# An attention and expert layer on one core: PV copies one step later, a reordered projection stage, and the sigmoid taken through tanh

## The chip, the core and the metric

The kernel runs on one core of a Trainium2 chip. A core has five engines that work through their own instruction lists and meet only at semaphores: TensorE (PE) multiplies matrices into PSUM, VectorE (DVE) reduces and combines, ScalarE (ACT) evaluates functions and copies, GpSimd (POOL) takes elementwise work on the side, and SyncE (SP) issues most transfers. The metric is the device time of one execution in microseconds; the median of several runs is compared.

## The reference, cut to what matters

Four batches of 1024 tokens of width 128 go through a 16-head attention with rotary embedding, a layer norm, a feed-forward layer with a router, and a second layer norm.

```python
def _L0_attn_ref(input_embeds, Wq, bq, Wk, bk, Wv, bv, Wo, bo):
    q, k, v = (split_heads(q), split_heads(k), split_heads(v))
    q, k = _apply_rope(q, k)
    scores = jnp.einsum('bhqd,bhkd->bhqk', q, k) * scale
    attn = jax.nn.softmax(scores, axis=-1)
    out = jnp.einsum('bhqk,bhkd->bhqd', attn, v)
    return out @ Wo.T + bo
...
def _L0_ffn_ref(x, w12, w3, shared_w1, shared_w2, shared_w3, router_w, expert_bias):
    shared = jax.nn.silu(xf @ shared_w1.T) * (xf @ shared_w2.T) @ shared_w3.T
    scores = jax.nn.sigmoid(xf @ router_w.T)
    _, top_idx = jax.lax.top_k(scores + expert_bias, TOP_K)
    gates = scores * mask
    h = jax.nn.silu(h1) * h2 * gates[:, :, None]
    routed = jnp.einsum('teh,edh->td', h, w3)
    return (shared + routed).reshape(b, s, d)
x = _layernorm(x + _L0_attn_ref(x, ...))
x = _layernorm(x + _L0_ffn_ref(x, ...))
```

## The kernel before

All orders are written out by hand: each engine has one block of code, and semaphores are counted up.

**Attention (0 to about 700 us).** One group `g` is one head of one batch; there are 64. A group has 16 steps `s`, eight key tiles `kt` for each half of the queries. In a step PE computes one block of transposed scores (L454, 128 x 512, into one of the three banks of `pE`), ACT turns it into probabilities (L914), and PE multiplies these with V (`pv_mm`, L406, four short matmuls for each key tile, summed up in `pO`). The softmax needs each row's maximum ahead of time, so in every even step PE also computes one plain score tile of 128 x 1024 for the head that comes 13 tiles later (L378, two matmuls into one of the two buffers of `ring`), and DVE reduces it (`row_max`, L658, eight per group, counted by `u`; the tile of step `s` is reduced at `u` = s/2). Odd products share the banks of `pE`: two projections of q or k (L386) at steps 0 and 2, one of v (L392) at step 5, and a transposition of the maxima (L401) at step 8. ACT evacuates each of them in its turn.

The tables `PV_AT` and `PV_LATE` say at which `kt` the PV matmuls of a half stand: key tiles 0 and 1 at `kt` 5, 2 at 6, 3 and 4 at 7, and 5, 6, 7 in the next half at `kt` 0, 1, 2. When a half is complete, DVE copies `pO` out (`copy_out`, L666), after the reduction `u` = 4 for the first half and after `u` = 0 of the next group for the second. PV of the next half may start only when that copy is done. PE may write a score tile only when the tile before the last is reduced (`max_done`), and a bank of `pE` only when ACT is done with the entry three places earlier (`e_done`). Each exponential waits for its scores (`e_full`) and, from the ninth on, also for `pv_done`, since it writes over a probability tile that PV read.

**Projection (about 700 to 742 us).** Eight groups `G` of 512 tokens. PE multiplies the heads' outputs with Wo and adds the input (`b1_proj`, L531 to L536), DVE takes the moments (`b1_group`, L739, then L719 and L726), POOL the power -0.5 (L1052), DVE the shift (L733), ACT normalises (L942, four instructions); PE transposes the result (`x1_tr`, L545), DVE casts it to bf16 (`x1tb_evac`, L712), ACT copies it (`x1t_evac`, L936) and PE forms the router's logits (`router`, L555). PE's loop runs projection of G, transposition of G-2, router of G-3. DVE does the cast of G-3 after the moments of G.

**Feed-forward (about 742 us to the end).** For each group 12 blocks: PE multiplies up (`ffn_up`, L587, four matmuls into one of two buffers `H`), ACT takes Silu (L960), DVE the product (`up`, L761), PE multiplies down (L600), DVE sums (L778 to L790). While the first group is worked on, DVE also runs the 16 router steps (`route`), two per block for the first four blocks and one per block after that. The sigmoid is exp(-x) on ACT (L948) and, on DVE, an addition (L827) and a reciprocal (L829).

## Time and profile before

| | us |
|---|---|
| median of 3 runs (lowest, highest) | 940.6 (940.27, 941.42) |
| profiled execution, its own time | 938.28 |
| its span, first to last instruction | 936.4 |
| PE busy | 872.4 (93%) |
| DVE busy | 852.5 (91%) |
| ACT busy | 715.8 (76%) |
| POOL busy | 490.9 (52%) |

The profiled execution is 2.3 us shorter than the median of the timed runs, and 1.9 us of its own time lie outside the span. The busy shares are means over three stages of different kinds; in attention three engines are busy nearly all the time, in the projection none is.

### The profile page before, as it was taken

Reading aid. Unit: us, or ns where it says so; the run is one execution under the profiler, and the core shown is the slowest. Engines: PE = TensorE matmul, PEld = TensorE weight load, DVE = VectorE, ACT = ScalarE, POOL = GpSimd, SP = SyncE. Lnnn points to the kernel's source line nnn. Section 1 sums busy time; section 2 is a strip of 40 time slices with the busy share of each in tenths; the row PEclk is TensorE's granted clock in tenths of the full one; section 3 lists DMA queues with packets and bytes.
Section 4 is the critical chain, followed back from the end, with each engine's and each line's share of the span. In section 5 each row is a group of like instructions: output and inputs, shape, how many; then the busy total and the mean of one; then the engine's idle time right before and its main releaser. Section 6 shows DMA issues by size and latency. Waiting matters only on the chain.

```text
span 936.4 us, 22240 instructions
## 1 busy us (share of the span) xinstructions
PE 872.4 (93%) x8201; PEld 553.4 (59%) x8201; DVE 852.5 (91%) x1374; ACT 715.8 (76%) x1415; POOL 490.9 (52%) x336
## 2 busy tenths in 40 slices
PE   3899999999999999999999999999987699999995
PEld 1355555555555555555555555555556579999985
DVE  6999999999999999999999999999954489999997
ACT  2599999999999999999999999999983443333330
POOL 2786766777777666776777667777152100000000
PEclk9999999999999999999999999999999799999998
DMA  6343332322232332332232333222111000000000
GB/s 166 111 102 78 69 75 64 70 58 58 59 68 59 75 74 65 63 58 58 58 69 62 69 77 68 60 58 58 36 24 47 1 1 12 13 12 12 12 12 23
DMA packets 60541, 51.82 MB, mean 55 GB/s; under 512 B 42258, under 2 KB 46354, under 8 KB 60306
## 3 DMA queue, kind: packets, MB, share of 16 engines
q1 hardware_dynamic: 60434, 50.41, 24.2%
q8 instruction: 65, 1.06, 0.5%
q14 instruction: 42, 0.34, 0.1%
HBM read 6.08 MB, written 2.10 MB: 9 GB/s over the span
## 4 chain that ended last, share of the span: by engine, by line
PE 46%; issue 27%; DVE 16%; ACT 9%; DMA 1%; SPq 0%; POOL 0%; POOLq 0%; DVEq 0%; ACTq 0%
PE pE L454 17%; PE ring L378 16%; DVE nmax L658 11%; PE pO L406 9%; ACT prob L914 8%; DVE o_sum L666 3%; PE pE L386 1%; PE ring L531 1%; DVE stat L739 1%; PE pE L531 1%; PE pE L392 0%; DMA qk_aug<-qk_aug 0%; DMA xT<-in_xT 0%; PE pE L401 0%; ACT xT L942 0%
## 5 line engine op out<-in xcount | busy, mean ns | idle before, releaser
L658 DVE TENSOR_REDUCE nmax<-ring 128x1 bf16<-128x1024 f32 x512 | 604.0, 1214 | 5.6 <-PE ring L378 5.4
L914 ACT ACTIVATE prob<-pE 128x512 bf16<-128x512 f32 x1024 | 546.5, 615 | 32.8 <-PE pE L454 23.4
L454 PE MATMUL pE<-qk_aug 128*128 128x512 bf16 x1024 | 377.1, 382 | 9.3
L378 PE MATMUL ring<-qk_aug 128*128 128x512 bf16 x1024 | 306.4, 381 | 19.7 <-DMA qk_aug<-qk_rope 6.2
L406 PEld LDWEIGHTS pO<-vt,prob 128*128 128x128 bf16 x4096 | 215.9, 98 | 127.8 <-ACT prob L914 0.6
L406 PE MATMUL pO<-vt,prob 128*128 128x65 bf16 x4096 | 249.7, 193 | 0.4 <-ACT prob L914 0.4
L997 POOL TENSOR_TENSOR qk_rope<-qk_cos,qk_swap 128x1024 bf16<-128x1024 bf16 x62 | 131.5, 2121 | 163.2 <-DMA qk_aug<-qk_aug 136.0
L378 PEld LDWEIGHTS ring<-qk_aug 128*128 128x128 bf16 x1024 | 92.8, 97 | 99.8 <-DVE nmax L658 41.6
L985 POOL TENSOR_TENSOR qk_cos<-qk_raw,cos 128x1024 bf16<-128x1024 bf16 x62 | 131.5, 2122 | 26.1 <-ACT qk_raw L885 13.9
L990 POOL TENSOR_TENSOR qk_swap<-qk_swap,sin 128x1024 bf16<-128x1024 bf16 x62 | 131.6, 2123 | 7.4 <-DMA qk_swap<-qk_raw 7.4
L454 PEld LDWEIGHTS pE<-qk_aug 128*128 128x128 bf16 x1024 | 94.7, 97 | 64.7 <-ACT prob L914 39.1
L1052 POOL TENSOR_TENSOR rstd<-var,power 128x4 f32<-128x4 f32 x16 | 16.1, 1008 | 214.6 <-DVE var L726 192.0
L885 ACT ACTIVATE qk_raw<-pE,bcol 128x512 bf16<-128x512 f32 x120 | 83.3, 694 | 3.5 <-PE pE L386 0.6
L666 DVE COPY o_sum<-pO 128x260 f32<-128x260 f32 x128 | 54.7, 427 | 30.1 <-PE pO L406 23.8
L977 POOL TENSOR_TENSOR stage<-o_sum,recip 128x512 bf16<-128x512 f32 x64 | 66.8, 1044 | 29.1 <-DVE recip L670 29.1
L960 ACT ACTIVATE prob<-ring 128x512 f32<-128x512 f32 x48 | 28.7, 597 | 55.6 <-PE ring L587 55.6
L960 ACT ACTIVATE prob<-pE 128x512 f32<-128x512 f32 x48 | 28.7, 597 | 55.5 <-PE pE L587 50.6
L386 PE MATMUL pE<-xT,wqkv 128*128 128x512 bf16 x120 | 45.5, 379 | 0.1
L587 PE MATMUL pE<-x1T,w_hi 128*128 128x512 f32 x96 | 43.1, 449 | 0.8 <-DVE arena L761 0.4
L587 PE MATMUL ring<-x1T,w_hi 128*128 128x512 f32 x96 | 42.1, 439 | 0.5 <-DVE arena L761 0.5
L880 ACT ACTIVATE vt<-pE 128x512 bf16<-128x512 f32 x62 | 40.2, 649 | 0.0
L761 DVE TENSOR_TENSOR arena<-prob,pE 128x512 f32<-128x512 f32 x48 | 32.8, 683 | 6.9 <-ACT prob L960 5.5
(111 smaller groups left out, 777.0 us busy)
## 6 DMA issues: line engine op xcount, KB each, us to landing
qk_swap<-qk_raw SPq DMA_DIRECT2D x128, 128.0 KB, 2.3
qk_aug<-qk_rope SPq DMA_DIRECT2D x128, 128.0 KB, 2.4
out_dram<-arena SPq DMA_DIRECT2D x8, 256.0 KB, 2.3
raw_w<-in_w_upT SPq DMA_DIRECT2D x4, 384.0 KB, 3.6
qk_aug<-nmax_t SPq DMA_DIRECT2D x64, 2.0 KB
xtok<-in_xtok SPq DMA_DIRECT2D x1, 1024.0 KB
qk_aug<-qk_aug SPq DMA_DIRECT2D x62, 2.0 KB, 2.0
xT<-in_xT SPq DMA_DIRECT2D x1, 768.0 KB, 6.0
```

What stands on the lines that cost most here:

```text
L378: mm = pe.matmul(ring[:, r, half * 512:half * 512 + 512], q_aug[:, par, h, q * P:q * P + P], k_aug[:, par, h, half * 512:half * 512 + 512] ...
L406: mm = pe.matmul(o_view[:, q, :], prob[:, kt, q * P:q * P + P], vt[:, par, kt, h, :], start=(kt == 0 and q == 0), stop=(kt == KT - 1), ski ...
L454: pe.matmul(pE[:, at % SLOTS, :], k_aug[:, par, h, kt * P:kt * P + P], q_aug[:, par, h, qh * HALF:qh * HALF + HALF], start=True, stop=True ...
L587: mm = pe.matmul(H[c % 2][k], (w_hi, w_lo)[part][:, b, :], x1T[:, bass.ts(G, 512)], start=(part == 0), stop=(part == 1))
L658: dve.tensor_reduce(nmax[:, hp, q:q + 1], ring[:, r, :], AX.X, ALU.max, negate=True).then_inc(max_done, 1)
L666: dve.tensor_copy(o_sum[:, hp, 4 * half:4 * half + 4, :], o_view).then_inc(out_copied, 1)
L885: act.activation(qk_raw[:, k, half * 512:half * 512 + 512], pE[:, slot, :], ACT.Identity, bias=bcol[:, k:k + 1]).then_inc(e_done, 1)
L914: act.activation(prob[:, s % PBUF, :], pE[:, at % SLOTS, :], ACT.Exp, scale=SCALE).then_inc(e_done, 1)
L977: pool.tensor_tensor(to, o_sum[:, hp, :, 0:DH], recip[:, hp, :].unsqueeze(2).to_broadcast([P, KT, DH]), ALU.mult).then_inc(scaled, 1)
L985: pool.tensor_tensor(qk_cos[:, k, :], qk_raw[:, k, :], cos[:], ALU.mult).then_inc(cos_done[k], 1)
L990: pool.tensor_tensor(qk_swap[:, k, :], qk_swap[:, k, :], sin[:], ALU.mult).then_inc(sin_done[k], 1)
L997: pool.tensor_tensor(qk_rope[:, k, :], qk_cos[:, k, :], qk_swap[:, k, :], ALU.add).then_inc(rope_done[k], 1)
```

## The change

1. `PV_AT`: key tiles 0 and 1 move from `kt` 5 to `kt` 6, so that 12 short matmuls stand there; DVE's two copies per group and the reciprocal move behind one more reduction.
2. The exponential's wait for `pv_done` is dropped.
3. In the projection stage DVE casts G-2, not G-3, after the moments of G. `projected` has three buffers instead of four, `flipped` and `row_c` move to other banks of PSUM. PE's loop ends after the eighth projection, and the first two feed-forward blocks of group 0 stand between the last transpositions and routers.
4. The sigmoid is 0.5 tanh(x/2) + 0.5: `Tanh` on ACT, one multiply-add on DVE; the router has 15 steps, two per block for the first three blocks.
5. One small `Silu` on a tile that nobody reads stands ahead of the normalisations.

```diff
-PV_AT = {5: (0, 1), 6: (2,), 7: (3, 4)}
+PV_AT = {6: (0, 1, 2), 7: (3, 4)}
...
-        projected = [ring[:, 0, 0:512], ring[:, 0, 512:1024], ring[:, 1, 0:512], pE[:, 2, :]]
-        flipped = [ring[:, 1, 512:1024], pE[:, 0, :]]
-        row_c = pE[:, 1, 0:D]
+        projected = [ring[:, 0, 0:512], ring[:, 0, 512:1024], ring[:, 1, 0:512]]
+        flipped = [ring[:, 1, 512:1024], pE[:, 2, :]]
+        row_c = pO[:, 0:D]
...
-            for G in range(NG + 3):
-                if G < NG:
-                    b1_proj(G)
-                if 0 <= G - 2 < NG:
-                    x1_tr(G - 2)
-                if G >= 3:
-                    router(G - 3)
-            pe.wait_ge(w_split, 2)
-            pe.wait_ge(ld_w3, 16)
-            pe.wait_ge(x1t_r, NG)
-            pe.wait_ge(x1t_b, NG)
...
+            for G in range(NG):
+                b1_proj(G)
+                if G >= 2:
+                    x1_tr(G - 2)
+                if G >= 3:
+                    router(G - 3)
+            x1_tr(NG - 2)
+            router(NG - 3)
+            pe.wait_ge(w_split, 2)
+            pe.wait_ge(x1t_r, 1)
+            ffn_up(0, 0, True)
+            x1_tr(NG - 1)
+            router(NG - 2)
+            ffn_up(0, 1, True)
+            router(NG - 1)
+            pe.wait_ge(ld_w3, 16)
+            pe.wait_ge(x1t_r, NG)
+            pe.wait_ge(x1t_b, NG)
...
-                for c in range(NBLK):
+                for c in range(2 if first else 0, NBLK):
...
-                    if u == 0 and g:
+                    if u == 1 and g:
                         copy_out(g - 1, (g + 1) % 2, 1, False)
-                    if u == 1 and g:
+                    if u == 2 and g:
                         reciprocals(g - 1, (g + 1) % 2)
-                    if u == 4:
+                    if u == 5:
                         copy_out(g, g % 2, 0, g < 2)
...
-            for G in range(NG + 3):
+            for G in range(NG + 2):
...
-                if G >= 3:
-                    x1tb_evac(G - 3)
+                if G >= 2:
+                    x1tb_evac(G - 2)
...
-                    return dve.tensor_scalar(sig1, sig, 1.0, None, ALU.add)
+                    return dve.tensor_scalar(sig, sig1, 0.5, 0.5, ALU.mult, ALU.add)
...
-                    return dve.reciprocal(sig, sig1)
...
-            ROUTE_STEPS = 16
+            ROUTE_STEPS = 15
...
-                    if g * 16 + s >= PBUF:
-                        act.wait_ge(pv_done, g * 16 + s - PBUF + 1)
...
+            act.activation(warm[:], power[:], ACT.Silu)
...
-            act.activation(sig.rearrange("p t e -> p (t e)"), logits, ACT.Exp,
-                           scale=-1.0).then_inc(eneg_done, 1)
+            act.activation(sig1.rearrange("p t e -> p (t e)"), logits, ACT.Tanh,
+                           scale=0.5).then_inc(tanh_done, 1)
```

**PE, steps 4 to 7 of a group in the middle of attention**, from the second block of transposed scores of steps 3 and 4 to that of step 7; `pE` takes transposed scores and projections, `ring` the score tiles, `pO` PV. Before:

```order
L454 MATMUL pE<-qk_aug 128x512 x2
L378 MATMUL ring<-qk_aug 128x512 x2
L454 MATMUL pE<-qk_aug 128x512
L406 MATMUL pO<-vt,prob 128x65 x8
L392 MATMUL pE<-wqkv,xT 128x128 x4
L454 MATMUL pE<-qk_aug 128x512
L378 MATMUL ring<-qk_aug 128x512 x2
L406 MATMUL pO<-vt,prob 128x65 x4
L454 MATMUL pE<-qk_aug 128x512
L406 MATMUL pO<-vt,prob 128x65 x8
```

Now:

```order
L455 MATMUL pE<-qk_aug 128x512 x2
L379 MATMUL ring<-qk_aug 128x512 x2
L455 MATMUL pE<-qk_aug 128x512
L393 MATMUL pE<-wqkv,xT 128x128 x4
L455 MATMUL pE<-qk_aug 128x512
L379 MATMUL ring<-qk_aug 128x512 x2
L407 MATMUL pO<-vt,prob 128x65 x12
L455 MATMUL pE<-qk_aug 128x512
L407 MATMUL pO<-vt,prob 128x65 x8
```

Eight of the PV matmuls have moved from ahead of the projection of v and the block of step 6 to behind both. At steps 13 and 14 the same eight move behind one block and one score tile.

**DVE, the moments of the fourth and fifth group of the projection stage and the casts behind them** (`qk_cos` is the tile that the cast writes). Before:

```order
L739 BN_STATS stat<-pE 128x6 x4
L717 MEMSET spacer 128x1
L719 BN_AGGR mv<-stat 128x2 x4
L726 TENSOR_SCALAR var<-mv 128x4
L733 SCALAR_TENSOR_TENSOR shift<-mv,rstd 128x4
L712 CAST qk_cos<-ring 128x512
```

Now, from the third group on:

```order
L748 BN_STATS stat<-ring 128x6 x4
L726 MEMSET spacer 128x1
L728 BN_AGGR mv<-stat 128x2 x4
L735 TENSOR_SCALAR var<-mv 128x4
L742 SCALAR_TENSOR_TENSOR shift<-mv,rstd 128x4
L721 CAST qk_cos<-ring 128x512
L748 BN_STATS stat<-ring 128x6 x4
```

The first cast stands behind the third group's moments, before it stood behind the fourth's; every later one moves up by one group too.

**PE, from the last router in the loop to the third feed-forward block.** Before (the last two routers stand together):

```order
L545 MATMUL ring<-ident,xT 128x128 x4
L555 MATMUL pO<-rw,qk_cos 128x8 x12
L545 MATMUL pE<-ident,xT 128x128 x4
L555 MATMUL pO<-rw,qk_cos 128x8 x24
L587 MATMUL pE<-x1T,w_hi 128x512
L587 MATMUL pE<-x1T,w_lo 128x512
```

Now:

```order
L546 MATMUL ring<-ident,xT 128x128 x4
L556 MATMUL pO<-rw,qk_cos 128x8 x12
L572 MATMUL pE<-x1T,w_hi 128x512
L572 MATMUL pE<-x1T,w_lo 128x512
L572 MATMUL pE<-x1T,w_hi 128x512
L572 MATMUL pE<-x1T,w_lo 128x512
L546 MATMUL pE<-ident,xT 128x128 x4
L556 MATMUL pO<-rw,qk_cos 128x8 x12
L572 MATMUL ring<-x1T,w_hi 128x512
L572 MATMUL ring<-x1T,w_lo 128x512
L572 MATMUL ring<-x1T,w_hi 128x512
L572 MATMUL ring<-x1T,w_lo 128x512
```

One block of four matmuls stands ahead of the last transposition, and one ahead of the last router. On ACT the one table load after attention moves:

```order
L939 ACTIVATE crow<-pO 128x128
L941 ACT_TABLE_LOAD
L941 ACTIVATE warm<-power 128x4
L951 ACTIVATE xT<-ring,shift,rstd 128x128 x12
L945 ACTIVATE x1T<-ring 128x512
```

It stands ahead of the first normalisation; before it stood between the sigmoid's exponential and the first Silu.

## Rows read from the trace of the kernel before

**Rows 1.** Waits of the whole span: us in total, times, longest

```profile
PEld ring L378 <- DVE nmax L658: 41.6, 82, 1.4
```

**Rows 2.** DVE's timeline, copies of the first half, 57 groups: start, us, instruction

```profile
61.94 0.43 DVE L666 COPY o_sum<-pO 128x260 f32<-128x260 f32 x1
...
649.86 0.43 DVE L666 COPY o_sum<-pO 128x260 f32<-128x260 f32 x1
```

**Rows 3.** PE's timeline, one turn of a group from step 6 to step 6

```profile
310.66 0.39 PE L454 MATMUL pE<-qk_aug 128*128 128x512 bf16 x1
...
312.12 0.59 PE L378 MATMUL ring<-qk_aug 128*128 128x512 bf16 x2
...
313.34 0.59 PE L378 MATMUL ring<-qk_aug 128*128 128x512 bf16 x2
...
315.21 0.38 PE L454 MATMUL pE<-qk_aug 128*128 128x512 bf16 x1
315.71 0.61 PE L378 MATMUL ring<-qk_aug 128*128 128x512 bf16 x2
...
317.38 0.38 PE L386 MATMUL pE<-xT,wqkv 128*128 128x512 bf16 x1
...
321.14 0.39 PE L454 MATMUL pE<-qk_aug 128*128 128x512 bf16 x1
```

**Rows 4.** Chain that ended last, same stretch, the eight PV matmuls of a step

```profile
316.65 0.24 PE pO L406 x8
```

**Rows 5.** ACT's timeline, same turn; idle time before it and its releaser in brackets

```profile
316.75 1.08 ACT L914 ACTIVATE prob<-pE 128x512 bf16<-128x512 f32 x2 [0.32 <-PE pE L454]
317.88 0.69 ACT L885 ACTIVATE qk_raw<-pE,bcol 128x512 bf16<-128x512 f32 x1
```

**Rows 6.** DVE's timeline, the reduction of the score tile of step 8

```profile
312.75 1.23 DVE L658 TENSOR_REDUCE nmax<-ring 128x1 bf16<-128x1024 f32 x1
```

**Rows 7.** PE's timeline in the projection stage, fourth group

```profile
709.73 0.61 PE L531 MATMUL pE<-wo,arena 128*128 128x128 bf16 x8
...
711.96 0.39 PE L545 MATMUL pE<-ident,xT 128*128 128x128 bf16 x4
714.40 0.46 PE L555 MATMUL pO<-rw,qk_cos 128*128 128x8 bf16 x12 [2.05 <-DVE qk_cos L712]
```

**Rows 8.** DVE's timeline in the projection stage, fourth and eighth group

```profile
712.16 0.89 DVE L739 BATCH_NORM_STATS2 stat<-pE 128x6 f32<-128x128 f32 x4 [2.03 <-PE pE L536]
...
734.97 0.89 DVE L739 BATCH_NORM_STATS2 stat<-pE 128x6 f32<-128x128 f32 x4 [4.31 <-PE pE L536]
```

**Rows 9.** ACT's timeline in the projection stage, third group and first copy

```profile
713.78 1.50 ACT L942 ACTIVATE xT<-ring,shift,rstd 128x128 bf16<-128x128 f32 x4 [2.10 <-DVE shift L733]
715.16 0.61 ACT L936 ACTIVATE x1T<-ring 128x512 fp32r<-128x512 f32 x1
```

**Rows 10.** Busy us by stretch, the granted clock third from the end

```profile
720.60:723.90 3.30, 3.21 (x31) 2.94 (x28) 0.48 (x3) 0.15 (x1) 0.00 (x0) 0.50 0.00 0
...
737.70:747.80 10.10, 7.25 (x56) 6.02 (x57) 4.30 (x7) 6.65 (x14) 0.00 (x0) 0.50 0.00 0
```

**Rows 11.** PE's timeline, start of the feed-forward stage

```profile
742.80 0.77 PE L587 MATMUL pE<-x1T,w_hi 128*128 128x512 f32 x1 [0.35 <-ACT x1T L936]
```

**Rows 12.** ACT's timeline, end of the projection stage

```profile
742.49 0.38 ACT L948 ACTIVATE qk_rope<-pO 128x256 f32<-128x256 f32 x1
742.89 1.28 ACT L960 ACT_TABLE_LOAD   x1
744.88 0.60 ACT L960 ACTIVATE prob<-pE 128x512 f32<-128x512 f32 x1 [0.71 <-PE pE L587]
```

**Rows 13.** DVE's timeline, first products of the feed-forward stage and the reciprocal

```profile
745.61 0.69 DVE L761 TENSOR_TENSOR arena<-prob,pE 128x512 f32<-128x512 f32 x1 [3.70 <-ACT prob L960]
...
746.53 1.75 DVE L829 RECIPROCAL qk_rope<-qk_rope 128x256 f32<-128x256 f32 x1
...
749.53 0.68 DVE L761 TENSOR_TENSOR arena<-prob,pE 128x512 f32<-128x512 f32 x1
```

More of the change, by code:

```diff
@@ L185, in build @@
         power = sb("power", [P, GT], F32)
+        warm = sb("warm", [P, GT], F32)
         var = sb("var", [P, 2, GT], F32)
@@ L261, in build @@
         logit_full = sem("logit_full")
-        eneg_done = sem("eneg_done")
+        tanh_done = sem("tanh_done")
         rt = sem("rt")
@@ L589, in ffn_up @@
                 mm.then_inc(h_full, 1)
+            fixed_row()
+            pe.wait_ge(r_split, 5)
+            for G in range(NG):
[16 more added lines that the diff above has]
+            pe.wait_ge(x1t_b, NG)
             def ffn_down(G, c, gp, first):
@@ L613, in _ @@
             ffn_group(0, 0, True)
-            pe.wait_ge(eneg_done, 1)
+            pe.wait_ge(tanh_done, 1)
             ffn_group(1, 1, False, True)
@@ L826, in route @@
                 if step == 0:
-                    return dve.tensor_scalar(sig1, sig, 1.0, None, ALU.add)
+                    return dve.tensor_scalar(sig, sig1, 0.5, 0.5, ALU.mult, ALU.add)
                 if step == 1:
-                    return dve.reciprocal(sig, sig1)
-                if step == 2:
                     return dve.tensor_tensor(sel, sig, each(ebias[:]), ALU.add)
-                if step == 8:
+                if step == 7:
                     return dve.scalar_tensor_tensor(sel, hot1, -LOWEST, sel, ALU.mult, ALU.add)
+                if step == 13:
+                    return dve.tensor_tensor(hot1, hot1, hot2, ALU.add)
                 if step == 14:
-                    return dve.tensor_tensor(hot1, hot1, hot2, ALU.add)
-                if step == 15:
                     return dve.tensor_tensor(gate, hot1, sig, ALU.mult)
-                hot, part = (hot1, step - 3) if step < 8 else (hot2, step - 9)
+                hot, part = (hot1, step - 2) if step < 7 else (hot2, step - 8)
                 if part == 0:
@@ L849, in route @@
                 return dve.tensor_tensor(hot, marks, spread_top(), ALU.is_equal)
-            ROUTE_STEPS = 16
+            ROUTE_STEPS = 15
             step = 0
-            dve.wait_ge(eneg_done, 1)
+            dve.wait_ge(tanh_done, 1)
             for c in range(NBLK):
```

2 lines of the change are left out of this document (removed).

## The prediction, made before the changed kernel ran

> **What bounds the kernel now.** I read the busy shares first (the table of the profile before), then the waits in total, then one turn of attention in the timelines of PE, ACT and DVE, and last the chain of waits and the timelines of the projection stage. In the waits the reader is to see that PE is held by DVE's reductions 82 times in attention, 41.6 us of weight loads [rows 1]. That total is not the gain that lies in it, so the place is followed round its loop.
>
> *Attention.* It repeats: from the third to the last of 57 copies there are 56 turns of (649.86 - 61.94) / 56 = 10.50 us [rows 2], and the single turn shown takes 321.14 - 310.66 = 10.48 us [rows 3]. In one turn PE starts the block of step 6, runs on without a wait until the score tile of step 14, and reaches the odd projection of step 0 after 317.38 - 310.66 = 6.72 us [rows 3]. ACT takes that projection 0.50 us later (317.88) [rows 5], and from there it works without a pause through two evacuations and four exponentials; PE's next block of step 6 waits for the end of the fourth, 321.14 - 317.88 = 3.26 us. So 6.72 + 0.50 + 3.26 = 10.48: PE bounds one part of the turn, ACT the other. Before step 6 PE waits for ACT, so what PE does there is free; after step 6 everything PE does counts. In the PE part one wait is large: the block of step 14 starts at 315.21, takes 0.22 to the next start, and the score tile starts at 315.71, so 0.28 us are lost there [rows 3]. It waits for a reduction which on DVE stands behind the copy.
>
> *Projection.* PE works for 711.96 - 709.73 = 2.23 us on a group, and then the router waits 2.05 us [rows 7], because DVE casts only after the moments of a projection that PE has just ended. From the fourth to the eighth group's moments it takes 734.97 - 712.16 = 22.81 us [rows 8], 5.7 per group, and 3.3 us of that are a stretch in which PE works at half clock, 720.6 to 723.9 [rows 10].
>
> **The change part by part.** The sum starts from the profiled execution (938.28 us, span 936.4) and is then set against the median, 2.3 us higher.
>
> *Later copies.* The reduction that the score tile of step 14 waits for (u = 5) now comes ahead of the copy. It is then bound by its own score tile, that of step 10: a reduction starts 0.63 us after PE starts its tile (312.75 against 312.12 for the tile of step 8) and takes 1.23 [rows 3, 6]. In return, eight PV matmuls, 0.24 us together [rows 4], leave step 5, where PE waits for ACT anyway, and stand behind the block of step 6, in the part that counts; at steps 13 and 14 the same move stays inside the part and costs nothing. A rest of the stall stays: the tile of step 10 stood 313.34 - 310.66 = 2.68 after step 6, now 2.92; its reduction is done and seen by PE at 2.92 + 0.63 + 1.23 + 0.05 = 4.83 (0.05 is PE's start behind the reduction's end, an estimate); PE is ready for the tile of step 14 at 315.43 - 310.66 = 4.77, so 0.06. Per turn 0.28 - 0.24 - 0.06 = -0.02, which is nothing; the twelve PV matmuls also cover small waits for ACT in steps 8 to 10, which I put at 0.04, an estimate. That leaves 0.02 a turn, times 56: **1 us off**. Bounds: without the rest of the stall and with all small waits covered 0.1 a turn, 6 us off; with twice the rest and none covered 0.08 more a turn, 4 us on. Late next are DVE (reduction u = 6 behind the copy, done about when PE wants step 0's tile) and the copy itself, which must end before the twelve PV matmuls; by the same sums it ends 0.1 ahead of them. What queues behind the later copy on DVE is the reciprocal, and behind that POOL's scaling, for which nobody waits in these turns.
>
> *One wait each.* ACT's one long wait for PE in a turn is 0.32 us, ahead of the exponential of step 15 [rows 5]. A second wait can sit only in such a gap. PE is in order and had done that PV long before, so the dropped wait never came last; its handling may shorten the gap. But the turn runs over the evacuation at 317.88, whose waits stay, so I take **0**; at most some 0.05 us a turn, 3 us off, and no loss, as nothing is added.
>
> *Projection order.* With the cast one group earlier, no router waits for it. What is late next: a transposition writes a bank that ACT must have copied (x1t_evac of two groups before), and ACT does that behind its normalisations. From a group's moments to ACT's start are 713.78 - 712.16 = 1.62 us [rows 8, 9], the copy starts 715.16 - 713.78 = 1.38 later and takes 0.61 [rows 9]: 3.61 us. PE's end is 0.22 ahead of the moments, so from the end of one projection to the transposition that waits for it are some 3.9 us, then transposition and router 0.55 (0.39 and 0.46 less their overlap [rows 7]), then a projection of 2.23: 6.7 us for two groups, 3.35 each. Four groups: 4 x 3.35 = 13.4 instead of 22.81, **9.4 off**. Three buffers instead of four do not bind: a projection needs the normalisation of three groups before, done about 1 us ahead of it.
>
> *The end of the stage.* From the last moments to the first Silu were 744.88 - 734.97 = 9.91 us [rows 8, 12]. Now 3.7 to the seventh transposition, 0.55, one feed-forward block of 1.75 at half clock (the first block before, from 742.80 to the Silu that waits for it at 744.88, took 2.0 with its drain, at half clock [rows 10, 11, 12]), last transposition and router 0.9, second block 1.3, last router 0.5, tanh 0.4 (the exponential took 0.38 [rows 12]): 9.1 with the half clock, 7.9 without. I take 8.9, **1.0 off**. The two blocks are no extra work; they come out of group 0, where nobody waited for them first.
>
> *Table load.* It took 1.28 us, and the Silu behind it waited 0.71 more, for PE [rows 12]. Now the blocks are there first, so the load would be in the open, had the small Silu not brought it forward to where ACT is idle before the first normalisation. Cost 0, already in the 8.9. The Trainium skill, page "ScalarE: Activation LUTs", section "Table sets: the hidden batching unit", lists tanh in the set of exp and a load for each change of set; by it the tanh behind the small Silu would bring two more loads, some 2.6 us by the row's duration. The built order has one load after attention [the order in the section on the change], so the rule doesn't change the sum.
>
> *Router steps.* Between the first product and the third there were 749.53 - 745.61 = 3.92 us with the reciprocal's 1.75 in them [rows 13]. Without it each distance is about (3.92 - 1.75 + 0.4) / 2 = 1.3, as a step of about 0.4 moves up: 1.3 off. The one step fewer lies in blocks that PE paces: 0. **1.3 off.**
>
> Sum: 1 + 0 + 9.4 + 1.0 + 1.3 = 12.7. From 938.28 to 925.6 for a profiled execution, span 923.7; against the median, 940.6 - 12.7 = **927.9 us**.
>
> **The rivals.**
>
> *A, the stall counts in full.* If PE still has time to spare behind step 6, the eight PV matmuls cost nothing there and the turn loses 0.28: 56 x 0.28 = 15.7 instead of 1. For it speaks the total of 41.6 us [rows 1]; against it that PE starts without a pause from step 6 to 14 [rows 3]. 940.6 - 15.7 - 11.7 = 913.2.
>
> *B, slower.* The stall at step 14 stays. If the reduction u = 5 is held as long as before (by its later score tile, or because the copy behind it holds u = 6 for step 0's tile), the turn keeps 0.28 and pays 0.24 for the moved PV: 56 x 0.24 = 13.4 on, 11.7 off, 942.3. It decides for slower from a stall of 0.25 us at steps 14 and 0 together (0.21 a turn on, 11.7 us), against 0.06 in my sum. Against it: the copy itself leaves the way of u = 5.
>
> *C, the projection gains half.* PE waits at each transposition and not at every second one (4 x 0.55 = 2.2), and two stretches still fall into half clock, each of which costs half of its 3.2 us of work [rows 10]: 5.4 less gain, 933.3. For it speaks the half clock in the stage before [rows 10]. The Trainium skill, page "TensorE: Matmul & The Clock Gate", section "HAM oscillation", says that short idle times between groups of matmuls suffice to make the clock swing; the stretch at 0.50 behind a router's wait agrees. With waits of 1 us in 6.7 instead of 2 in 5 it could go either way.
>
> **How the numbers follow.** Forecast 0.68, A 0.12, B 0.06, C 0.14. Around the forecast: attention from 6 off to 4 on, up to 3 off for the single wait, the stage 1 either way: 940.6 - 6 - 3 - 12.7 = 918.9, and 940.6 + 4 - 10.7 = 933.9. So 918 to 934 takes in C's 933.3 and leaves out A and B, 0.18. About 0.2%, 1.9 us, is what a measurement of this kernel can tell from no change: faster than 938.7 are the forecast, A and C, 0.94 less 0.02 for a sum of all bad ends, which goes to the same; B is slower.
>
> **What would show it.** In attention: turns of 10.42 to 10.48; DVE no longer idle ahead of its copies; PE's wait ahead of the score tile of step 14 below 0.1; PE's wait ahead of the block of step 6 longer by 0.25. In the projection: no router waiting for a cast, transpositions of every second group waiting for ACT's copy about 1 us, the first Silu about 12 us earlier, one table load ahead of the normalisations. A turn of 10.2 would be A; above 10.6, B. The prediction is wrong if ACT's work between the evacuation of step 0 and the exponential of step 4 is not a fixed 3.26, or if the moments of the projection come further apart than 3.4.

## The result, and the profile after

| | before | changed |
|---|---|---|
| median (lowest, highest), us | 940.43 (940.17, 941.42) | 926.01 (924.92, 927.91) |
| profiled execution, its own time | 938.28 | 926.8 |
| its span | 936.4 | 925.0 |

The ratio is 0.9847, 95% interval 0.9827 to 0.9867. The profiled executions lie 11.5 us apart, the medians 14.4. To see where the 11.4 us of span went, I cut it at rows that both traces have. Two rows of before that stand in no group yet, the product that opens the projection stage (PE's timeline) and the twelfth product of the feed-forward stage (DVE's timeline):

```profile
700.03 0.55 PE L518 MATMUL pE<-wo,bvb 128*128 128x128 bf16 x7 [0.72 <-DVE o_sum L666]
```

```profile
759.88 0.68 DVE L761 TENSOR_TENSOR arena<-prob,ring 128x512 f32<-128x512 f32 x1
```

| stretch | before | changed | off | forecast |
|---|---|---|---|---|
| attention, to the opening product | 700.03 | 698.89 | 1.14 | 1 |
| from there to the moments of the fourth group | 12.13 | 12.13 | 0 | 0 |
| fourth to eighth moments | 22.81 | 13.43 | 9.38 | 9.4 |
| eighth moments to first Silu | 9.91 | 9.07 | 0.84 | 1.0 |
| first Silu to first product | 0.73 | 0.73 | 0 | 0 |
| first to twelfth product | 14.27 | 14.02 | 0.25 | 1.3 |
| from there to the end | 176.5 | 176.7 | -0.2 | 0 |

**Attention.** PE's timeline of the changed kernel, the block of step 5 and one turn from step 6 to step 6, answers to [rows 3]:

```profile
309.40 0.38 PE L455 MATMUL pE<-qk_aug 128*128 128x512 bf16 x1
...
310.30 0.39 PE L455 MATMUL pE<-qk_aug 128*128 128x512 bf16 x1
...
310.95 0.53 PE L407 MATMUL pO<-vt,prob 128*128 128x65 bf16 x12
...
314.57 0.59 PE L455 MATMUL pE<-qk_aug 128*128 128x512 bf16 x2
315.07 0.61 PE L379 MATMUL ring<-qk_aug 128*128 128x512 bf16 x2
...
316.98 0.38 PE L387 MATMUL pE<-xT,wqkv 128*128 128x512 bf16 x1
...
320.74 0.39 PE L455 MATMUL pE<-qk_aug 128*128 128x512 bf16 x1
```

And the block of step 5 in PE's timeline of before:

```profile
309.77 0.38 PE L454 MATMUL pE<-qk_aug 128*128 128x512 bf16 x1
```

ACT's timeline, the evacuation that [rows 5] showed at 317.88:

```profile
317.48 0.69 ACT L892 ACTIVATE qk_raw<-pE,bcol 128x512 bf16<-128x512 f32 x1
```

DVE's timeline, copies: the third and the 59th of the first half, and two in the turn above:

```profile
63.85 0.42 DVE L675 COPY o_sum<-pO 128x260 f32<-128x260 f32 x1
...
314.93 0.42 DVE L675 COPY o_sum<-pO 128x260 f32<-128x260 f32 x1
...
319.79 0.42 DVE L675 COPY o_sum<-pO 128x260 f32<-128x260 f32 x1
...
649.86 0.42 DVE L675 COPY o_sum<-pO 128x260 f32<-128x260 f32 x1
```

The stall ahead of the score tile of step 14 is almost gone: two blocks take 0.44 between starts, and 315.07 - 314.57 = 0.50. The twelve PV matmuls stand behind the tile of step 6. So the loop reads 316.98 - 310.30 = 6.68 for PE's part (6.72 before), 0.50 to ACT's evacuation, and 320.74 - 317.48 = 3.26 for ACT's part. From the block of step 5 to that of step 6 it is 310.30 - 309.40 = 0.90, and before 310.66 - 309.77 = 0.89; eight matmuls of 0.24 have left this place, so PE's wait there is longer by 0.25, as forecast. The mean turn is (649.86 - 63.85) / 56 = 10.46 against 10.50, the median 10.461 against 10.482; below, "turn" is this median. DVE has no idle time ahead of the copies of this turn. In the waits of the whole span (us in total, times, longest) the 41.6 us of [rows 1] are 28.5. A PEld row counts idle time of the weight loads, and that is more than PE loses: ahead of the score tile at 315.07 it is 0.20, where the matmuls lose 0.06.

```profile
PEld ring L379 <- DVE nmax L667: 28.5, 82, 1.4
```

**Projection.** DVE's moments of the fourth and eighth group answer to [rows 8], PE's transpositions (L546) to [rows 7]:

```profile
711.02 0.89 DVE L748 BATCH_NORM_STATS2 stat<-ring 128x6 f32<-128x128 f32 x4 [1.43 <-PE ring L537]
...
724.45 0.89 DVE L748 BATCH_NORM_STATS2 stat<-ring 128x6 f32<-128x128 f32 x4 [1.73 <-PE ring L537]
```

```profile
714.78 0.38 PE L546 MATMUL ring<-ident,xT 128*128 128x128 bf16 x4 [1.04 <-ACT x1T L945]
...
717.54 0.39 PE L546 MATMUL pE<-ident,xT 128*128 128x128 bf16 x4
...
721.49 0.38 PE L546 MATMUL ring<-ident,xT 128*128 128x128 bf16 x4 [1.03 <-ACT x1T L945]
...
728.20 0.38 PE L546 MATMUL ring<-ident,xT 128*128 128x128 bf16 x4 [3.28 <-ACT x1T L945]
```

Every second transposition waits 1.03 us for ACT's copy, no router waits, and the pace is 13.43 / 4 = 3.36 a group. This stretch took 13.41 to 13.43 in all twelve profiled runs with the early cast. Behind the last projection PE stands for 3.28 us.

**End of the stage and the feed-forward stage.** ACT's timeline answers to [rows 12], DVE's first and twelfth product to [rows 13], and the busy times by stretch (PE, PEld, DVE, ACT, POOL; the granted clock is third from the end) to [rows 10]:

```profile
699.98 1.28 ACT L941 ACT_TABLE_LOAD   x1
701.27 0.21 ACT L941 ACTIVATE warm<-power 128x4 f32<-128x4 f32 x1
...
733.24 0.38 ACT L957 ACTIVATE qk_rope<-pO 128x256 f32<-128x256 f32 x1 [1.22 <-PE pO L556]
733.52 0.59 ACT L969 ACTIVATE prob<-pE 128x512 f32<-128x512 f32 x1
```

```profile
734.25 0.69 DVE L770 TENSOR_TENSOR arena<-prob,pE 128x512 f32<-128x512 f32 x1 [2.85 <-ACT prob L969]
...
748.27 0.69 DVE L770 TENSOR_TENSOR arena<-prob,ring 128x512 f32<-128x512 f32 x1
```

```profile
711.00:724.45 13.45, 11.38 (x228) 11.10 (x226) 8.53 (x49) 7.96 (x20) 4.03 (x4) 1.00 0.01 2
...
729.90:740.10 10.20, 8.96 (x46) 6.90 (x47) 5.83 (x12) 4.02 (x9) 0.00 (x0) 0.50 0.00 0
740.10:748.30 8.20, 8.20 (x32) 5.01 (x30) 7.18 (x15) 4.44 (x8) 0.00 (x0) 1.00 0.01 2
```

One table load stands ahead of the normalisations, and tanh and Silu follow each other without another. The projection ran at full clock from the fourth to the eighth moments, where before that held two stretches at half clock: the 720.6 to 723.9 of [rows 10] and another from 730.8 to 734.2. But behind the wait of 3.28 us the granted clock fell from 1.00 to 0.50 (2.4 to 1.2 GHz), from 729.9 to 740.1. Over most of the first blocks PE, not DVE, set the pace: a block of four matmuls takes it 737.81 - 736.10 = 1.71 there, and the products come 1.5 to 1.7 apart behind the second, with 0.23 and 0.68 of idle time of DVE ahead of the fourth and fifth.

### The profile page after: what moved, and what is told of

Same layout as the page of the kernel before. It is cut to its first block, busy times and chain, and to the rows that moved or that the text cites. A ratio compares the mean times of both kernels' runs of the same rounds, so it can differ in the third digit from the quotient of the medians.

```text
span 925.0 us, 21098 instructions
## 1 busy us (share of the span) xinstructions
PE 854.2 (92%) x8074; PEld 535.2 (58%) x8201; DVE 845.4 (91%) x1373; ACT 727.5 (79%) x1416; POOL 490.4 (53%) x336
## 3 DMA queue, kind: packets, MB, share of 16 engines
q8 instruction: 65, 1.06, 0.5%
## 4 chain that ended last, share of the span: by engine, by line
PE 43%; ACT 27%; issue 22%; DVE 7%; DMA 1%; ACTq 0%; POOL 0%; POOLq 0%; SPq 0%; DVEq 0%
ACT prob L921 17%; PE ring L379 16%; PE pE L455 15%; PE pO L407 9%; ACT qk_raw L892 8%; DVE nmax L667 5%; PE ring L532 1%; PE pE L387 1%; ACT xT L951 1%; DMA xT<-in_xT 0%; DVE stat L748 0%; PE pE L402 0%; DVE o_sum L675 0%; DMA qk_aug<-qk_rope 0%; ACTq L934 0%
## 5 line engine op out<-in xcount | busy, mean ns | idle before, releaser
L921 ACT ACTIVATE prob<-pE 128x512 bf16<-128x512 f32 x1024 | 552.1, 608 | 15.7 <-PE pE L455 5.1
L455 PE MATMUL pE<-qk_aug 128*128 128x512 bf16 x902 | 327.2, 381 | 32.3 <-ACT prob L921 22.8
L379 PE MATMUL ring<-qk_aug 128*128 128x512 bf16 x1019 | 309.8, 386 | 9.6 <-DMA qk_aug<-qk_rope 6.6
L407 PEld LDWEIGHTS pO<-vt,prob 128*128 128x128 bf16 x4096 | 198.2, 98 | 105.9 <-DVE o_sum L675 14.2
L407 PE MATMUL pO<-vt,prob 128*128 128x65 bf16 x4096 | 228.8, 193 | 0.9 <-DVE o_sum L675 0.4
L379 PEld LDWEIGHTS ring<-qk_aug 128*128 128x128 bf16 x1024 | 88.1, 97 | 91.2 <-DVE nmax L667 28.5
L572 PE MATMUL ring<-x1T,w_lo 128*128 128x512 f32 x96 | 39.1, 407 | 0.0
```

The costliest lines, as they stand in the source:

```text
L379: mm = pe.matmul(ring[:, r, half * 512:half * 512 + 512], q_aug[:, par, h, q * P:q * P + P], k_aug[:, par, h, half * 512:half * 512 + 512] ...
L407: mm = pe.matmul(o_view[:, q, :], prob[:, kt, q * P:q * P + P], vt[:, par, kt, h, :], start=(kt == 0 and q == 0), stop=(kt == KT - 1), ski ...
L455: pe.matmul(pE[:, at % SLOTS, :], k_aug[:, par, h, kt * P:kt * P + P], q_aug[:, par, h, qh * HALF:qh * HALF + HALF], start=True, stop=True ...
L572: mm = pe.matmul(H[c % 2][k], (w_hi, w_lo)[part][:, b, :], x1T[:, bass.ts(G, 512)], start=(part == 0), stop=(part == 1))
L921: act.activation(prob[:, s % PBUF, :], pE[:, at % SLOTS, :], ACT.Exp, scale=SCALE).then_inc(e_done, 1)
```

## Experiments

The theory: attention gives nothing, because the removed stall and the moved PV matmuls cancel; the cast order carries most of the gain; the dropped wait is worth nothing; the router term is there, but covered by half clock in the profiled run. The rivals: the copies alone give the attention its gain, or the PV order does; the projection gains by buffers and loop length; the missing 1.05 us belong to the new order itself. The first four runs take attention's two edits apart.

**Both moves in attention undone, the dropped wait kept.**

```diff
-PV_AT = {6: (0, 1, 2), 7: (3, 4)}
+PV_AT = {5: (0, 1), 6: (2,), 7: (3, 4)}
...
-                    if u == 5:
+                    if u == 4:
```

(and the second copy and the reciprocal at `u` 0 and 1.)

> The changed kernel with its PV table and its copies put back to their old places; the dropped wait and everything after attention stay as changed. My theory: moving PV and copies together is worth 0.02 to 0.03 us a turn, so the turn goes back from 10.46 to 10.48 us and the time is 1 to 2 us above the changed kernel, about 927.5. Rival A (the stall counted in full and something else took it back): the turn would go up by 0.2 or more. Rival 'one wait': if the dropped wait is what gave the 0.02, the turn stays at 10.46.

Measured: 929.38 us (925.65 to 930.52), ratio 0.9883 (0.9861 to 0.9905), turn 10.482, to the digit that of before. The total can't tell this from the changed kernel, as the single runs spread over 5 us. The turn can: the dropped wait, still dropped in this run, brings nothing, and the two moves 0.02 a turn.

**Copies early again, PV as changed.**

```diff
-                    if u == 5:
+                    if u == 4:
```

(and `u` 0 and 1 for the second copy and the reciprocal.)

> PV stays at its new place, the copies and the reciprocal go back to their old one, so the stall ahead of the score tile of step 14 comes back and the eight PV matmuls still stand behind step 6. My theory: 10.46 + 0.28 - 0.06 = 10.68 to 10.72 us a turn, some 13 us above the changed kernel, 938 to 940. Rival A (PV costs nothing behind step 6): 10.48, within 2 us of the changed kernel.

Measured: 952.98 us (952.09 to 954.17), ratio 1.0142 (1.0127 to 1.0157), turn 10.919. That is 0.44 a turn above before, not the 0.24 expected. The chain that ended last, in order of time (start, us, what), shows why:

```profile
313.66 0.14 PE pO L407 x4
...
313.82 0.43 DVE o_sum L675
314.25 1.15 DVE nmax L667
...
315.44 0.61 PE ring L379 x2
316.05 0.37 PE pO L407 x12
```

The 0.24 are paid twice. At step 6 the twelve PV matmuls make the last PV of the half later, and the copy, the reduction behind it and the score tile of step 14 each wait for the one before. At step 14 the eight matmuls that stood ahead of the stall, in its slack, now stand behind it. PE's part grows from 6.72 to 317.36 - 310.20 = 7.16.

**PV as before, copies late.**

```diff
-PV_AT = {6: (0, 1, 2), 7: (3, 4)}
+PV_AT = {5: (0, 1), 6: (2,), 7: (3, 4)}
```

> The copies stay late, PV goes back to key tile 5 in both halves. My theory: at step 13 PV now waits for the copy behind reduction u = 5. Copy done 2.68 + 0.63 + 1.13 + 0.43 + 0.05 = 4.92 after step 6, PV ready at 4.31, so a new wait of 0.6; the score tile of step 14 comes at 5.38 instead of 5.05: turn 10.8, about 20 us above the changed kernel. Rival: the copy is never late, the stall is gone and PV is back where PE waits for ACT: 10.20 us a turn, 14 us below.

Measured: 948.96 us (947.55 to 950.28), ratio 1.0098 (1.0083 to 1.0113), turn 10.815. PE's timeline has the new wait at step 13, where PV of the second half wants the bank that the late copy still reads:

```profile
312.89 0.42 PE L407 MATMUL pO<-vt,prob 128*128 128x65 bf16 x8 [0.45 <-DVE o_sum L675]
```

So each edit alone costs 0.33 to 0.44 a turn, and together they break even. But only the copy of the first half, at step 13, holds anything; it left open whether PV of the first half had to move at all.

**PV of the first half as before, of the second half as changed.**

```diff
-PV_AT = {6: (0, 1, 2), 7: (3, 4)}
+PV_AT = ({5: (0, 1), 6: (2,), 7: (3, 4)}, {6: (0, 1, 2), 7: (3, 4)})
...
-                        for k in PV_AT.get(kt, ()):
+                        for k in PV_AT[qh].get(kt, ()):
```

> PV of the first half goes back to key tile 5 (step 5, where PE waits for ACT), PV of the second half and all copies stay as changed. My theory: the 0.24 us behind step 6 go, the stall at step 14 stays at 0.06: turn 10.46 - 0.24 = 10.22, 13 us below the changed kernel, about 913. The PV of step 5 waits about 0.1 us for the copy, in a place where PE waits anyway. Rival (ACT is the bound of the whole turn now, since it works without a pause from the maxima's copy to the evacuation of step 0): turn stays at 10.4 or more, less than 4 us.

Measured: 916.8 us (916.37 to 917.95), ratio 0.976 (0.9744 to 0.9776), turn 10.264: 0.20 below the changed kernel. PE's timeline, step 6, the odd projection of step 0, step 6:

```profile
305.63 0.39 PE L455 MATMUL pE<-qk_aug 128*128 128x512 bf16 x1
...
312.13 0.38 PE L387 MATMUL pE<-xT,wqkv 128*128 128x512 bf16 x1
...
315.89 0.39 PE L455 MATMUL pE<-qk_aug 128*128 128x512 bf16 x1
```

PE's part is 6.50, ACT's 3.76 with the start, as before. The eight matmuls went back to step 5, where PE waits for ACT; 0.18 of their 0.24 come back, and most of the rest, some 0.05, are the small waits for ACT at steps 8 to 10 that the twelve had covered. Its first to twelfth product took 12.90, with no half clock there; this bears on the router term.

**The same, and the second half's copy early again.**

```diff
-                    if u == 1 and g:
+                    if u == 0 and g:
                         copy_out(g - 1, (g + 1) % 2, 1, False)
-                    if u == 2 and g:
+                    if u == 1 and g:
```

> The changed kernel with the PV order of the first half as before (key tiles 0 and 1 at step 5, 2 at step 6), as in the run that measured 916.8 us, and in addition with the second half's copy again behind the first reduction of the next group and its reciprocal behind the second. Only the first half's copy stays one reduction later. Theory: the later copy of the first half alone removes the stall ahead of the score tile of step 14, and that copy of the second half was in nobody's way, so the turn stays at 10.22 to 10.28 us. What it mends are the last three groups, where no reduction stands between the copies: they took 10.19 us with the late copy of the second half, since PV of step 5 waited for it, and should take 9.8 again as before, 1.1 us in three groups; about 915.6 us. Rival: with the copy early DVE waits again for the last PV of the half (the 23.8 us of waiting before copies in the kernel before, 0.37 for each of 65), the next reduction is late by that, and the turn rises to 10.45: about 927 us.

Measured: 916.4 us (913.25 to 917.82), ratio 0.975 (0.9726 to 0.9775), turn 10.267. The three turns from group 58 to 61 took 9.79 each in place of 10.19, 1.2 us together. (What sets them apart is not what I expected: the reductions are still there, but no q and k are projected any more, and DVE works through these turns without idle time.) With the late copy PV of step 5 waited there, as a row of PE's timeline of the run above shows:

```profile
654.62 0.42 PE L407 MATMUL pO<-vt,prob 128*128 128x65 bf16 x8 [0.64 <-DVE o_sum L675]
```

The medians don't tell the two kernels apart: in the profiled run here one turn in the start-up was 1.06 longer, for a reason that stays open. The rival (the turn back at 10.45) is out.

**The dropped wait put back.**

```diff
+                    if g * 16 + s >= PBUF:
+                        act.wait_ge(pv_done, g * 16 + s - PBUF + 1)
```

> The changed kernel with the second wait of the exponentials, for the PV of the tile that is written over, put back, and nothing else. Theory: this wait was never the last to come, and a second satisfied wait costs ACT, which waits for PE anyway, nothing: turn 10.46 us as in the changed kernel, time 926 us, difference 0 (within 1 us). Rival: the second wait costs each exponential some 0.05 us in latency; where PE waits for ACT's entry in the ring of transposed scores, at one or two of the 16 steps, that is on PE's path, 0.05 to 0.1 us for each turn, and the time rises by 3 to 6 us.

Measured: 927.29 us (926.48 to 928.52), ratio 0.9872 (0.9855 to 0.9889), turn 10.462 against 10.461. The second wait makes no difference that these runs show.

**The cast one group later again.**

```diff
-                if G >= 2:
-                    x1tb_evac(G - 2)
+                if G >= 3:
+                    x1tb_evac(G - 3)
```

> The changed kernel, but DVE casts the group three back after the moments again, as before; PE's order, the three buffers and the two feed-forward blocks stay as changed. Theory: the order of the casts is most of the projection's gain, since the router of a group then waits until the moments of the group three later: from the moments of the fourth group to those of the eighth 20 to 23 us in place of 13.4, so the time rises by 7 to 10 us, to about 934 us. PE waits for the cast ahead of routers again, about 2 us at each second one. Rival: the gain came from PE's shorter loop and the other banks, and the casts only went along: 13.4 to 15 us stay, and the time rises by no more than 1.5 us.

Measured: 937.27 us (935.49 to 941.35), ratio 0.9977 (0.9962 to 0.9991), 10.0 above the run with the wait put back, which stood beside it. PE's timeline, a router:

```profile
713.04 0.46 PE L556 MATMUL pO<-rw,qk_cos 128*128 128x8 bf16 x12 [2.06 <-DVE qk_cos L721]
```

Fourth to eighth moments take 735.80 - 710.80 = 25.00, all routers wait again for 1.9 to 2.1, and the clock was granted at 0.5 from 719.7 to 736.7; from the fourth to the eighth moments the projections ran at 275 ns a matmul (L532) instead of 219. The longer half clock is the likely reason why it takes more than the 22.81 of before, which held 6.8 us of half clock. Where both ran at full clock, from the fourth to the fifth moments, it is 715.79 - 710.80 = 4.99 against 717.15 - 712.16 = 4.98 before and 2.76 with the early cast. So the projection's gain hangs on the cast order; the buffers and the shorter loop bring none without it.

**The two feed-forward blocks behind the last router again.**

```diff
             x1_tr(NG - 2)
             router(NG - 3)
             pe.wait_ge(w_split, 2)
             pe.wait_ge(x1t_r, 1)
-            ffn_up(0, 0, True)
             x1_tr(NG - 1)
             router(NG - 2)
-            ffn_up(0, 1, True)
             router(NG - 1)
...
+            ffn_up(0, 0, True)
+            ffn_up(0, 1, True)
```

> The changed kernel with the first two feed-forward blocks moved back behind the last router; everything else as changed. Theory: the blocks fill a stretch in which PE waits for ACT's copies of the last groups. Behind the last router they take 1.0 to 1.5 us each on PE's path, and the first Silu comes 1 to 2 us later, measured from the moments of the eighth group (9.07 us in the changed kernel, 10 to 11 here); the time rises by 1 to 2 us, if the clock's half-speed stretch at the start of the feed-forward stage has the same length. Rival: the first Silu is held by ACT's normalisations and copies and by the sigmoid alone, not by the blocks: 9.1 us stay, and the time does not change.

Measured: 927.78 us (926.59 to 928.36), ratio 0.9875 (0.9858 to 0.9891). The first Silu comes 9.76 after the eighth moments (725.78), 0.69 later than the 9.07 of the changed kernel and not the 1 to 2 expected. ACT's timeline:

```profile
733.30 0.38 ACT L957 ACTIVATE qk_rope<-pO 128x256 f32<-128x256 f32 x1
735.53 0.60 ACT L969 ACTIVATE prob<-pE 128x512 f32<-128x512 f32 x1 [1.85 <-PE pE L572]
```

The first block is now late for ACT by 1.85, but the sigmoid is earlier, since the last router has no block ahead of it. The total shows no difference to the run with the wait put back (927.29). That run has the blocks in the changed order, and its first Silu came 735.53 - 725.69 = 9.85 after its eighth moments. Its ACT timeline, and its busy times by stretch:

```profile
735.53 0.59 ACT L971 ACTIVATE prob<-pE 128x512 f32<-128x512 f32 x1
```

```profile
728.10:734.90 6.80, 5.46 (x45) 4.06 (x46) 1.55 (x3) 4.16 (x11) 0.18 (x1) 0.50 0.00 0
```

In both runs the clock fell early, 2.5 and 2.4 us after the eighth moments, against 5.4 in the changed kernel's first profiled run. So the 0.69 go with the clock, and at a like clock the place of the two blocks makes no difference that shows (9.76 and 9.85).

**The changed kernel once more**, beside the three runs below.

> The changed kernel once more, beside the three that follow, so that they are compared on one chip: about 926 us, turn 10.46 us. In its profiled run the clock was granted at 0.5 from 729.9 us for 10.24 us, over the first feed-forward blocks, and the first product came 14.03 us ahead of the twelfth; in the run with the PV order of the first half put back the same work had 3.4 us of half clock and took 12.90. Theory: the length of that stretch, not the code, makes the difference, so a second profiled run of the same kernel may show either, and a shorter stretch goes with 12.9 to 13.5. Rival: the 14.03 us belong to the changed order and come again whatever the clock shows.

Measured: 927.38 us (926.73 to 928.62), ratio 0.9873 (0.9855 to 0.9891). Its PE waited the same 3.28 us ahead of the transposition, and then the clock (busy times by stretch) fell for a short stretch only:

```profile
731.60:735.00 3.40, 3.40 (x29) 2.16 (x28) 0.69 (x1) 1.50 (x3) 0.00 (x0) 0.50 0.00 0
735.00:749.20 14.20, 12.51 (x55) 7.30 (x52) 11.75 (x25) 7.35 (x13) 0.00 (x0) 1.00 0.00 1
```

```profile
736.31 0.69 DVE L770 TENSOR_TENSOR arena<-prob,pE 128x512 f32<-128x512 f32 x1 [2.84 <-ACT prob L969]
...
749.20 0.69 DVE L770 TENSOR_TENSOR arena<-prob,ring 128x512 f32<-128x512 f32 x1 [0.26 <-ACT prob L969]
```

First to twelfth product: 749.20 - 736.31 = 12.89. The same code gives 14.02 under the long half-clock stretch and 12.89 under the short one. The router term is 14.27 - 12.89 = 1.38 here; the rival that the order costs it falls.

**PE kept busy in the wait**: twelve products whose result nobody reads.

```diff
+            for _ in range(12):
+                pe.matmul(pE[:, 0, :], ident[:], wo[:, 0:4, :].rearrange("p c d -> p (c d)"), start=True, stop=True)
             x1_tr(NG - 2)
```

> The changed kernel with 12 extra products of 128 x 512 on PE, whose result nobody reads, ahead of the transposition of the seventh group, where PE stood for 3.28 us waiting for ACT's copy, shortly before the clock fell at 729.9 us. They take about 2.6 us, so they fit into the wait. Theory: the clock falls because PE stood still; with the wait filled the half-clock stretch at the start of the feed-forward stage is absent or shorter than 3.5 us, the first to the twelfth product take 12.9 us, and the time is 0.5 to 1.5 us below that of the changed kernel in the same comparison. Rival: the clock falls there whatever PE did ahead (it also fell at 14.7 us in one run, with PE at work since 4 us or less), and the extra products only push the transposition: time the same or up to 1 us more.

Measured: 924.77 us (923.63 to 926.26), ratio 0.9846 (0.9827 to 0.9864); the median is 2.6 below the changed kernel beside it, more than the 0.5 to 1.5 expected, and the intervals of the two ratios overlap. PE's timeline and the busy times by stretch:

```profile
724.81 2.75 PE L585 MATMUL pE<-wo,ident 128*128 128x512 bf16 x12
728.23 0.38 PE L546 MATMUL ring<-ident,xT 128*128 128x128 bf16 x4 [0.68 <-ACT x1T L947]
```

```profile
733.10:746.10 13.00, 12.30 (x44) 7.12 (x44) 11.81 (x26) 6.39 (x11) 0.00 (x0) 1.00 0.01 1
```

No half clock at the start of the feed-forward stage; the first Silu comes 7.95 after the eighth moments, 1.12 earlier than with half clock in the second block, and first to twelfth product take 12.90. The rival falls for this place. In all ten profiled runs that have the wait of some 3.28 us unfilled, the clock fell 2.4 to 5.4 us after the eighth moments; in the two with the products in it, this one and the last below, it did not. The 1.12 us are shown, and against the run with the long half-clock stretch another 14.02 - 12.90 = 1.12. The rest of the 2.6 between the medians was not taken apart; half-clock stretches elsewhere differ from run to run too, such as one from 14.8 to 28.4 us in the profiled run of the changed kernel beside it. The Trainium skill, page "TensorE: Matmul & The Clock Gate", section "HAM oscillation", describes idle time between groups of matmuls that makes the next group run slow; these runs agree.

**The sigmoid by exponential and reciprocal again**, in 16 router steps, without the small Silu.

```diff
-                    return dve.tensor_scalar(sig, sig1, 0.5, 0.5, ALU.mult, ALU.add)
+                    return dve.tensor_scalar(sig1, sig, 1.0, None, ALU.add)
...
+                    return dve.reciprocal(sig, sig1)
...
-            ROUTE_STEPS = 15
+            ROUTE_STEPS = 16
...
-            act.activation(warm[:], power[:], ACT.Silu)
...
-            act.activation(sig1.rearrange("p t e -> p (t e)"), logits, ACT.Tanh,
-                           scale=0.5).then_inc(tanh_done, 1)
+            act.activation(sig.rearrange("p t e -> p (t e)"), logits, ACT.Exp,
+                           scale=-1.0).then_inc(tanh_done, 1)
```

> The changed kernel with the sigmoid as before: exponential of the negated logits on ACT, an addition and a reciprocal on DVE in 16 router steps (two per block for the first four blocks), and no small Silu ahead of the normalisations. Theory by two terms: the second load of a function table comes back between the sigmoid and the first Silu, 1.28 us; it lies beside PE's blocks only in part, so the first Silu comes 1.0 to 1.3 us later after the moments of the eighth group (10.1 to 10.4 us in place of 9.07); and the router's two dearer steps cost DVE 1.2 us more in the first four blocks, so that first to twelfth product take 14.1 to 14.3 us at full clock in place of 12.9. Together 1.5 to 2.5 us more than the changed kernel. Rival: the load is hidden behind PE's products and the router's steps behind PE at half clock, so nothing is seen: within 0.5 us.

Measured: 929.4 us (928.24 to 931.51), ratio 0.9897 (0.9878 to 0.9915), 2.0 above the changed kernel beside it. ACT's and DVE's timelines:

```profile
733.65 0.38 ACT L959 ACTIVATE qk_rope<-pO 128x256 f32<-128x256 f32 x1 [1.22 <-PE pO L556]
734.05 1.28 ACT L971 ACT_TABLE_LOAD   x1
735.35 0.60 ACT L971 ACTIVATE prob<-pE 128x512 f32<-128x512 f32 x1
```

```profile
736.08 0.69 DVE L770 TENSOR_TENSOR arena<-prob,pE 128x512 f32<-128x512 f32 x1 [4.27 <-ACT prob L971]
...
737.00 1.75 DVE L838 RECIPROCAL qk_rope<-qk_rope 128x256 f32<-128x256 f32 x1
...
750.36 0.69 DVE L770 TENSOR_TENSOR arena<-prob,ring 128x512 f32<-128x512 f32 x1
```

The load is in the open: from the sigmoid's function to the Silu 1.70 against 0.28, so 1.42, and the first Silu comes 10.50 after the eighth moments (9.07 in the changed kernel), a little more than the 10.1 to 10.4 expected. First to twelfth product take 14.28, 1.39 more than under the short stretch, 0.26 more than under one as long as its own (730.2 to 740.5 at 0.50). Both terms are there, and the second is small where the first blocks run at half clock. The Trainium skill, page "ScalarE: Activation LUTs", section "What ACT_TABLE_LOAD costs", gives some 1.28 us for the load and 1.38 more for a drain; the load agrees, the drain doesn't show in the 1.42.

**Both improvements together**: the PV order of the first half, the early second copy and the twelve products.

> The PV order of the first half as before, the second half's copy early (the run that measured 916.4 us), and in addition the 12 extra products on PE that fill its wait ahead of the transposition of the seventh group. Theory: the two are independent, so this takes 916.4 less what the extra products bring the changed kernel in the same comparison, 0.5 to 1.5 us: about 915.4 us, turn 10.27 us, first to twelfth product 12.9 us. Rival: in the kernel without the extra products that stretch was short already (3.4 us of half clock, 12.89 us), so there is nothing to gain and it stays at 916.4 us.

Measured: 914.0 us (913.86 to 915.33), ratio 0.9733 (0.9719 to 0.9748), turn 10.265, first Silu 7.95 after the eighth moments, first to twelfth product 12.90. It is faster than the kernel before and than the changed one (0.9873). In its profiled run no half clock stood at the start of the feed-forward stage. Against the same kernel without the products (0.975, 0.9726 to 0.9775) the intervals overlap, so the last 2 us of the median are likely, not shown; the 9.07 - 7.95 = 1.12 ahead of the first Silu are.

## Why the prediction was right, and where it wasn't

*Attention, 1 us.* Its steps held. PE's part was to shrink from 6.72 to 6.70 and did to 6.68; the rest of the stall was put at 0.06 and is 0.06; ACT's 0.50 and 3.26 did not move. The small covers at steps 8 to 10, an estimate of 0.04, are borne out by the run that undid the first half's PV move: 0.18 came back of 0.24. The end of attention also holds the start-up, where single runs differ by about 1 us, so that the 1.14 of the table is no proof by itself; the turns carry the argument, 0.021 x 56 = 1.2.

*Rival B's price failed.* I put a stall that stays at 0.24 a turn for the moved PV, 942.3 us; the run with early copies and late PV shows 0.44 and 953.0. The step behind it is "at steps 13 and 14 the same move stays inside the part and costs nothing". That holds only while step 14 has no stall: with one, work ahead of it is free and work behind it is not, so the second eight matmuls cost as well, and the first eight also delay the stall's own release. The rival had the right mechanism at half its size. The same question, asked of each half, also shows that PV of the first half need not move, which is the 0.20 a turn that this change leaves.

*Rival A* wasn't this kernel: the eight matmuls did count behind step 6. The turn of 10.26 that I tied to it appears when they go back.

*One wait each, 0.* Right, 10.461 with one wait and 10.462 with two.

*Projection, 9.4.* Right: 3.36 a group by the wait that the forecast named, ACT's copy at every second transposition. The three buffers don't bind. The working counted one half-clock stretch of 3.3 in the 22.81 of before; there were two, but the 13.4 were added up from other rows. Rival C did not come: with waits of 1.03 the clock stayed at 1.00, with the 2.06 of the late cast it fell. What the prediction cites on short idle times from the Trainium skill, page "TensorE: Matmul & The Clock Gate", stands on that page in the section "A second HAM failure mode: psum-queue depth-cycling"; at waits of 1.03 no run here shows it.

*End of the stage, 1.0: near in size, in part by luck.* It measured 0.84. The forecast had the first block at half clock and the second at full; it was the other way. Its figure without half clock, 7.9, is the 7.95 of the runs with PE kept busy. With half clock the 9.07 depends on when the clock falls: 9.06 to 9.08 came in the seven profiled runs of this order where that was 4.3 to 5.4 us after the eighth moments, and 9.85 and 9.86 in the two where it was 2.4 and 3.1. Before, it fell 2.7 after them and the stretch took 9.91, so at a like clock, by one profiled run of before, the gain is some 0.05. Of the parts, a table load in the open would have cost 1.4, and for the place of the two blocks no gain is shown.

*Router steps, 1.3: the step that failed in the profiled run.* It measured 0.25. The working took DVE as what paces the first blocks, as it does with the reciprocal in them. Without the reciprocal PE is next, and at half clock a block takes it 1.71, longer than DVE's 1.3. With the changed kernel's blocks at full clock the term is 1.38, so the size was right for a condition that the prediction didn't state, although [rows 10] showed half clock in that very place.

*Sum and median.* 12.7 forecast; 11.4 by the spans, 14.4 and, in the later comparison, 11.7 by the medians. Single runs of one kernel differ by 2 to 6 us, so these differences are not explained one by one.

## What to carry to other kernels

Before moving work across a stall, ask of each place whether the work now stands ahead of the wait (free) or behind it (paid), and whether it also delays what ends the wait; and when one edit makes room for another, undo it place by place, since half of it may be paid for nothing. When an expensive step leaves an engine, write down what the next engine takes per block at either level of its clock before counting the gain. A long wait of PE just ahead of a stage that PE bounds may cost more than its own length, and filling it can pay.

## What the runs showed of the hardware

Two executions of the same changed kernel, both behind a PE wait of 3.28 us, had the clock granted at 0.5 from 729.9 to 740.1 and from 731.6 to 735.0, which made 1.1 us of difference in the same twelve blocks. A 128 x 512 matmul of those blocks (the w_lo rows) took 0.39 at full and 0.63 at half clock. In ten profiled runs with this wait the clock fell 2.4 to 5.4 us after the eighth moments. With products that serve for nothing but to fill it, it stayed up in both profiled runs, and the first Silu came 7.95 after those moments instead of 9.07. A switch of function tables on ACT cost 1.42 us on the path, hardly more than the 1.28 of the load itself.
